# Fifteen more expert tiles turned by DMA, and the fold's factors loaded in quarters

### What does this kernel compute?

```python
# experts: 2 of 8 for each row
h = jnp.einsum('bsd,edh->bseh', x, W1) * jax.nn.silu(jnp.einsum('bsd,edh->bseh', x, W3))
expert_out = jnp.einsum('bseh,ehd->bsed', h, W2)
out = jnp.einsum('bsed,bse->bsd', expert_out, w_full)
...
# butterfly: 10 stages, strides 1 to 512
for stage in range(weights.shape[0]):
    s = 2 ** stage
    nb = dim // (2 * s)
    yr = y.reshape(*lead, nb, 2, s)
    a = yr[..., 0, :]
    b = yr[..., 1, :]
    w = weights[stage].reshape(nb, s, 2, 2)
    na = w[..., 0, 0] * a + w[..., 0, 1] * b
    nb2 = w[..., 1, 0] * a + w[..., 1, 1] * b
    y = jnp.stack([na, nb2], axis=-2).reshape(*lead, dim)
...
h = butterfly(jnp.einsum('bsd,dh->bsh', x, W_exp) + b_exp, up_weights, D_HIDDEN)
h = butterfly(jax.nn.gelu(h + up_bias, approximate=False), down_weights, D_HIDDEN)
y = jnp.einsum('bsh,hd->bsd', h, W_con) + b_con
```

### What does the change do?

Which tiles go by DMA is a new condition, and the counts in the waits follow from it. The factors of stage n + 1 are loaded during stage n, in four parts of 256 KB, one after each multiplication; before, those of stage n + 2 were loaded whole, after stage n.

```diff
-            by_dma = lambda t: BY_DMA <= t < DMA_END
+            by_dma = lambda t: (BY_DMA <= t or t % 2 == 1) and 3 <= t < DMA_END
+            by_pe_upto = lambda t: sum(not by_dma(u) for u in range(t + 1))
+            dmas_upto = lambda t: sum(by_dma(u) for u in range(t % 2, t + 1, 2))
...
-                                pe.wait_ge(s_hT[t % 2], 16 * ((t - 2 - BY_DMA) // 2 + 1))
+                                pe.wait_ge(s_hT[t % 2], 16 * dmas_upto(t - 2))
...
-                            if t - 3 >= BY_DMA:
-                                act.wait_ge(s_hT[(t - 1) % 2], 16 * ((t - 3 - BY_DMA) // 2 + 1))
+                            if t >= 3 and dmas_upto(t - 3):
+                                act.wait_ge(s_hT[(t - 1) % 2], 16 * dmas_upto(t - 3))
...
-                    def load(n):
-                        w, s, _ = plan[n]
-                        pool.dma_start(bw[:, n % 2, :, :].rearrange("p k f -> p (k f)"),
-                                       w[s].rearrange("k i j -> (k i j)").unsqueeze(0).broadcast_to([P, 2 * F])
-                                       ).then_inc(s_bw[n % 2], 16)
+                    QUARTER = F // 8
+
+                    def load(n, q):
+                        if n < len(plan):
+                            w, s, _ = plan[n]
+                            at = q * QUARTER
+                            pool.dma_start(bw[:, n % 2, at:at + QUARTER, :].rearrange("p k f -> p (k f)"),
+                                           w[s].rearrange("k i j -> (k i j)")[4 * at:4 * (at + QUARTER)].unsqueeze(0)
+                                           .broadcast_to([P, 4 * QUARTER])).then_inc(s_bw[n % 2], 16)
...
-                    def rotate(a, b, w, flip, t):
+                    def rotate(a, b, w, flip, t, after=lambda q: None):
 
                         aa, ab, ba, bb = (0, 2, 1, 3) if flip else (0, 1, 2, 3)
                         TT(out=t[0], in0=w(aa), in1=a, op=ALU.mult).then_inc(s_bo, 1)
+                        after(0)
                         TT(out=t[1], in0=w(ab), in1=b, op=ALU.mult).then_inc(s_bo, 1)
+                        after(1)
                         TT(out=t[2], in0=w(ba), in1=a, op=ALU.mult).then_inc(s_bo, 1)
+                        after(2)
                         count[0] += 3
                         link(TT(out=t[3], in0=w(bb), in1=b, op=ALU.mult))
+                        after(3)
                         TT(out=a, in0=t[0], in1=t[1], op=ALU.add).then_inc(s_bo, 1)
                         count[0] += 1
                         link(TT(out=b, in0=t[2], in1=t[3], op=ALU.add))
...
-                    load(0)
+                    for q in range(4):
+                        load(0, q)
                     for j in range(2):
                         pool.wait_ge(s_ast[j], 16 * (NP // 2))
-                    load(1)
...
-                        pool.wait_ge(s_bw[n % 2], 16 * (n // 2 + 1))
+                        pool.wait_ge(s_bw[n % 2], 64 * (n // 2 + 1))
...
-                               [x[:, y, :].rearrange("p (k s) -> p k s", s=st) for x in (bt, by) for y in range(2)])
-                        if n + 2 < len(plan):
-                            load(n + 2)
+                               [x[:, y, :].rearrange("p (k s) -> p k s", s=st) for x in (bt, by) for y in range(2)],
+                               lambda q: load(n + 1, q))
```

More of the change, by code:

```diff
@@ L1199, in _ @@
                             gated(t)
-                            act.wait_ge(s_ht4, BASE_T4 + (t if t <= BY_DMA else t - DMA_END + BY_DMA))
+                            act.wait_ge(s_ht4, BASE_T4 + by_pe_upto(t - 1))
                             if t >= 4:
```

### What does the profiler show before the change?

How to read it: one execution, slowest core, us unless ns; L and a number is a source line. 1 busy time by engine, 2 the same in 40 slices (tenths; PEclk the granted TensorE clock), 3 DMA queues, 4 the chain that set the end, 5 groups by cost and what they waited for, 6 DMA issues and landing times. The chain is left out here.

```text
span 1011.1 us, 25537 instructions
## 1 busy us (share of the span) xinstructions
PE 932.0 (92%) x8820; PEld 723.3 (72%) x8820; DVE 664.5 (66%) x1556; ACT 510.0 (50%) x1015; POOL 563.2 (56%) x718
## 2 busy tenths in 40 slices
PE   4888888869999899999999999859999999999998
PEld 3666665658888666666666665549999988898997
DVE  5998999948777444444445454578899855656653
ACT  3887888832665222222222222254454547667764
POOL 6777788612777399999999930275656301001000
PEclk9999999979999999999999999969999999999999
DMA  5689888778999468886755656343544221111110
GB/s 121 142 201 202 202 195 174 138 236 297 309 326 353 141 164 203 223 207 169 161 122 117 139 107 136 85 125 116 167 140 130 76 72 44 46 61 41 42 53 32
DMA packets 219378, 152.01 MB, mean 150 GB/s; under 512 B 139040, under 2 KB 203904, under 8 KB 217472
## 3 DMA queue, kind: packets, MB, share of 16 engines
q1 hardware_dynamic: 209984, 115.80, 46.7%
q0 software_dynamic: 9280, 34.67, 10.3%
HBM read 70.72 MB, written 48.10 MB: 118 GB/s over the span
## 5 line engine op out<-in xcount | busy, mean ns | idle before, releaser
L1187 ACT ACTIVATE sg<-Ge 128x512 f32<-128x512 f32 x71 | 42.4, 597 | 169.8 <-PE Ge L1131 169.8
L1131 PE MATMUL Ye<-wm,hT 128*128 x852 | 105.0, 273 | 0.2 <-DVE hT L1226 0.2
L1131 PE MATMUL Ge<-wm,xT 128*128 x414 | 100.6, 379 | 0.9 <-issue 0.9
L1131 PEld LDWEIGHTS Ye<-wm,hT 128*128 128x128 f16 x852 | 83.1, 98 | 24.7 <-issue 1.4
L1131 PE MATMUL Ue<-wm,xT 128*128 x414 | 100.6, 379 | 0.0
L2000 ACT ACTIVATE gf<-H,bup,wdesc 128x256 f32<-128x256 f32 x128 | 71.8, 564 | 53.6 <-DVE g L1973 33.8
L2029 PE MATMUL H<-T6s,wm 128*128 128x256 f16 x768 | 94.0, 273 | 2.3 <-PEq L1437 1.6
L2041 PE MATMUL Y<-wm,g 128*128 128x256 f16 x768 | 93.8, 273 | 1.4 <-DVE g L1973 1.4
L1973 DVE SCALAR_TENSOR_TENSOR g<-gf,g 128x512 f16<-128x512 f32 x64 | 44.3, 692 | 72.3 <-ACT g L2005 72.3
L422 DVE TENSOR_REDUCE nmx<-S 128x8 bf16<-128x1024 f32 x64 | 78.1, 1220 | 16.1 <-PE S L582 15.7
L2029 PEld LDWEIGHTS H<-T6s,wm 128*128 128x128 f16 x768 | 75.0, 98 | 11.6 <-issue 1.9
(11 more groups left out here) (295 smaller groups left out, 2329.2 us busy)
## 6 DMA issues: line engine op xcount, KB each, us to landing
stage<-in_L_ffn_W_dram SPq DMA_DIRECT2D x24, 512.0 KB, 6.8
xs_d<-zeros SPq DMA_DIRECT2D x36, 256.0 KB, 3.9
ys_d<-ye SPq DMA_DIRECT2D x71, 128.0 KB, 2.1
bw<-in_L_ffn_up_weights_dram POOLq DMA_DIRECT2D x7, 1024.0 KB, 5.8
bw<-_L_ffn_down_weights_dram POOLq DMA_DIRECT2D x7, 1024.0 KB, 5.6
xb<-in_x_dram SPq DMA_DIRECT2D x16, 256.0 KB, 3.7
cb<-in_ctx_dram SPq DMA_DIRECT2D x16, 256.0 KB, 3.8
x_d<-x SPq DMA_DIRECT2D x32, 128.0 KB, 3.2
```

The lines of the kernel that those rows point to most:

```text
L1131: last = nc.tensor.matmul(bank, left[:, xp, c, :], wm[:, kind, bass.ds(e, 1), wp, c * width:(c + 1) * width], start=i == 0 and c == 0, sto ...
L1187: nc.scalar.activation(sg4[:, t % 2, :], Ge[t % 2][:, :], ACT.Silu, scale=1 / (XS * WS)).then_inc(s_sl4, 1)
```

### How long did it take before?

| | before |
|---|---|
| time, median of three | 1012.85 us |
| profiled execution: time / span | 1013.06 / 1011.1 us |
| TensorE matmul busy | 932.0 us (92%) |
| VectorE busy | 664.5 us (66%) |
| GpSimd busy | 563.2 us (56%) |
| ScalarE busy | 510.0 us (50%) |
| TensorE's mean granted clock | 0.978 |
| experts: first transpose into HT / last | 353.6 / 649.4 us |

### Faster or slower?

The kernel now needs 1.9% more time.

The changed kernel takes 1033.38 us (median of four runs, 1028.3 to 1036.32) against 1013.3 us for the kernel before: a ratio of 1.0187, interval 1.016 to 1.0215. It is slower by about 20 us.

A forecast was written before the change was run, and what follows sets the result against it. It took TensorE as the limit where the change acts, but GpSimd's stages as deciding when tile 41 goes on: the 6.5 us gain becomes a wait, 527 - 524 = +3 us, so 1012.85 + 3, about 1015.5 us, range 1006 to 1023.

The forecast's parts named there:

- Where the gain should come from: Tiles 3 to 31, odd: 15 x 0.43 = 6.5 us saved on TensorE, reaching tile 41's bias fold at 517.5 us, not 524.0.
- Where it was expected to go: Tile 41: GpSimd's stages end after TensorE arrives, so the whole 6.5 us gain becomes a wait of TensorE, +3 us.
- the end of the stages at "about 527 us": GpSimd's fourteen rotation stages, ended at 500.2 us before: about 523 us with issues and waits, plus 4 us for landings.
- Issues: On GpSimd, 52 issues of loads in place of 13, each 0.57 us, a quarter costing as much as a whole load.
- Waits of 0.30 us after an addition: On GpSimd, 13 issues behind a 0.30 us wait in place of 12; with the issues, +22.5 us.
- Waits for quarters to land: In 13 GpSimd stages, a last quarter landing in 3.5 to 4 us costs some 0.3 us more each, 4 us.
- The start: Start of GpSimd's stages: about 0.3 us more for the three further issues.
- the shift of the fold's start, 527 - 524: Bias fold in tile 41: TensorE goes on at 527 us in place of 524, a loss of 3 us.
- Late transposes of odd tiles disappear in the same wait: Ahead of tile 41: late DMA transposes of odd tiles vanish in TensorE's wait for GpSimd; no size given.
- The later folds have more room: Folds behind tile 41: more room before they need GpSimd; no size given.
- The prediction's slower way: Quarters about a microsecond late in every stage, 13 us in all; stages end at 536 us, kernel about 1024 us.

### Why was the prediction wrong?

**The main cause.** The changed kernel is slower because GpSimd finishes its fourteen rotation stages at 535.2 us in place of 500.2, and TensorE, which needs them for the bias fold in tile 41, stands still for 5.7 us and then runs at half clock. With that fold moved five tiles later (to tile 46) and nothing else changed, the kernel took 1015.3 us in place of 1033.4. The traces put 9.8 of these 18 us to the fold's own stretch, tiles 41 to 52; 7.0 us between the two traced executions lay ahead of it, where their programs are the same. With the quarters alone, no tile moved, TensorE waited 8.8 us at the same place, went on at the same moment (535.35 against 535.29 us), and the kernel took 1026.0 us.

**Where the gain should come from: right.** A tile turned by DMA takes 3.90 us and one with transposes on TensorE 4.33, so 15 tiles can give 6.5 us. With the odd tiles turned by DMA, no quarters, and 12 of the 14 loads of factors left out the kernel took 1007.4 us against 1012.9, a gain of 5.5 us.

**Where it was expected to go: right in kind.** The prediction said that GpSimd's added issues of loads would move the end of its stages past TensorE's arrival at tile 41 and turn the gain into a wait. That is what happened. It gave 1015.5 us all the same, with an upper end of 1023, and the measured time is 1033.4.

**The step that failed first: the end of the stages at "about 527 us".** It was 535.2, so the shift was 35 us and not 27. The terms, from GpSimd's rows in the trace of the changed kernel:

- Issues: 40 more of 0.57 us behind the first multiplication, 22.8 us. The guess that a quarter costs as much to issue as a whole load was right: 0.567 us in the median against 0.57 to 0.58.
- Waits of 0.30 us after an addition: these now also stand ahead of ten issues of other matrices, 3.0 us that the prediction left out. In the kernel before, the whole load was issued ahead of those and took this wait; the quarters are issued earlier in the stage.
- Waits for quarters to land: the estimate was 4 us, and after the first stage 5.9 us were measured (7.9 in all), in bursts of up to 2.5 us and not 0.3 in each stage. A quarter landed in 4.4 us in the median, 7.3 at most, where 3.5 to 4 had been estimated. One further stall of 1.9 us ahead of an issue, in the thirteenth stage, has no releaser in the trace; its cause is open. It stands at the same issue, at 1.93 us, in all three traces of kernels with quarters.
- The start: the first multiplication begins at 356.9 us in place of 354.4, 2.5 us where 0.3 had been put. 2.0 of them are a wait for the first four quarters.

Together 36.1 us, 1.1 more than the measured 35.0; the recorded lengths of GpSimd's instructions overlap the next ones by 1.2 us more than before, and the other small differences cancel. What the prediction had too small is then, in the main, the 3.0 us it left out, 2.2 us at the start, and 1.9 us each of the waits for quarters and the stall. The waits in question, from the waits of the changed kernel's GpSimd; columns: who waited for whom, us in total, times, longest.

```profile
POOL bt L1305 <- DMA bw<-_L_ffn_down_weights_dram: 4.5, 4, 2.5
POOL bw L1292 <- POOL by L1312: 3.6, 12, 0.3
POOL bt L1305 <- DMA bw<-in_L_ffn_up_weights_dram: 3.4, 3, 2.0
POOL bw L1292 <- issue: 1.9, 1, 1.9
```

The Trainium skill, "DMA: Bandwidth & Descriptors", in the section "Issuing engines are not separate DMA queues", says that the time an engine's sequencer spends on initiating a DMA is usually small relative to the DMA itself. The trace agrees for one quarter, 0.57 us of 4.4 to landing. Fifty-two of them on GpSimd, whose end TensorE waits for, are still 30 us.

**The step that was missing: what a wait of TensorE costs beyond the wait.** The prediction took the loss as the shift of the fold's start, 527 - 524. The fold started 11.3 us later (535.3 against 524.0), but the silu of tile 42 came 15.3 us later. The 4 us between are the clock: the granted clock was 1.00 up to 530 us, TensorE then had nothing to do until 535.3, and from 536 to 542 us it was granted 0.50, 1.2 GHz, with the fold at 3.57 us against 1.84 and the product Ge at 2.77 against 1.46. With the quarters alone the same was seen, 0.50 behind 8.8 us of waiting; with the fold moved to tile 46 it stayed at 1.00. With the stages' end 8 us later and these 4 us, the forecast of 1015.5 would have been about 1028, what the profiled execution took. The Trainium skill, "TensorE: Matmul & The Clock Gate", in the section "What's actually happening", tells of these same two speeds, and that an idle array falls back to the slower one; the trace agrees, by the 0.50 above.

**"Late transposes of odd tiles disappear in the same wait": true in the traced execution, and badly underrated.** The prediction gave them no size. In fact TensorE reached the fold at about 529.6 us and not at 517.5: late transposes cost it 8.4 us by tile 32 and some 2.5 us more up to tile 41, which is more than the 6.5 us that the odd tiles save. (In the trace with the fold moved, the same program up to tile 41, they cost 3.8 us by tile 32.) Since GpSimd ended at 535.2 us all the same, this lateness shortened TensorE's wait and did not move the moment at which it went on: with the quarters alone that moment was the same. The silu of tile 41, ahead of the wait for GpSimd, was already 5.2 us late. With the odd tiles turned by DMA and the loads left whole, the kernel took 1030.8 us though nothing waited for GpSimd in tile 41; a transpose issued 0.9 us behind a load of 1024 KB came 10 us later. The DMA engines' share of busy time from 360 to 500 us was 0.73 in the kernel before and 0.94 in the changed one. The Trainium skill, "DMA: Bandwidth & Descriptors", in the section "Issuing engines are not separate DMA queues", also says that DMAs issued by different engines run on the same 16 DMA engines and interleave; the run with 12 of the loads left out agrees, as the median landing of SyncE's transposes in that stretch fell from 5.4 to 3.1 us when GpSimd's loads were gone.

**"The later folds have more room": right.** From tile 42 to tile 70 the difference to the kernel before went only from 15.3 to 16.1 us, and the fold behind tile 55 was not waited for.

**The prediction's slower way: the right moment, in part by luck.** It had quarters a microsecond late in each stage, 13 us in all, the stages ending at 536 us, and 1024 us for the kernel. The moment is right within a microsecond, but late quarters made up 5.9 us behind the first stage, and the rest came from terms that it did not have. It too left out the clock.

**Open.** The timed runs of the changed kernel spread over 8 us and lie up to 8 us above the profiled one, so that some 5 us of its median are in no trace. In the same way the odd tiles add 7.4 us to the quarters alone by the medians (1033.4 against 1026.0) and 1.8 us by the profiled executions. Late landings change from run to run (8.4 against 3.8 us above, for the same program) and are the likely reason, but that isn't shown.

### What carries over to other kernels?

Ask of an engine off the critical path when somebody next waits for it, and how far ahead of that it is: GpSimd had 24 us in hand, and 40 more issues of 0.57 us with their waits spent 35. Splitting a transfer to let others through costs the issuing engine the full price per part, so it belongs on an engine with time to spare, or where the consumer can be moved later, as the fold was here: 18 us by the medians, of which the traces show 10 where the wait had been. But the change with the fold moved is still no faster than the kernel before (1015.3 against 1012.9 us). A transpose moved from TensorE to DMA saves 0.43 us only while it lands in time; next to loads of 1024 KB late landings cost 17.9 us over 14 tiles in the one execution with a trace. And a wait of TensorE costs more than its length: here 5.7 us of waiting brought about 4 us of half clock behind it.

### What had not been expected

- An issue of 256 KB and one of 1024 KB hold GpSimd for the same 0.57 us, and compute doesn't run beside it: the multiplication ahead ends at 499.54 us, the issue is recorded at 499.48, and the next multiplication starts at 500.06.
- The two halves of the change don't add up: 13 us lost with the quarters alone, 18 us with the odd tiles alone, 20 us with both. The quarters make the late transposes cheaper (8.4 against 17.9 us by tile 32), and what is left of their cost falls into the wait for GpSimd, whose end is set by the later of two engines.
- TensorE came back at half clock behind a stall for one transpose too. In the kernel with the odd tiles alone a Ye behind 3.95 us of idling took 2.61 us in place of 1.47, and the granted clock of that stretch (395 to 400 us) was 0.74.
